# Half-size expert slots in a two-layer mixture of experts: padding to 64 rows, with the weights of two experts in one tile

## The diff under test

Each expert's list is padded to a multiple of 64, so there are at most 23 half tiles (12 tiles) in the first stage and 39 half tiles (20 tiles) in the second; the two halves of a tile may have two experts. `up` runs once for each half, with that half's weights and 64 moving columns. `down` is no longer split by partitions but by output rows: for each half, 64 columns of the hidden activations are stationary on all 128 partitions, the half's down weights move, and the two halves write the two partition halves of one PSUM bank. The first half's down weights are read in place, at an address that TensorE loads from the table; the second half's are copied to a buffer, by VectorE in the first stage and ScalarE in the second. In the first stage, up weights are loaded from HBM for each half tile, and those of expert 0 ahead of the table. In the second stage all up weights are loaded into SBUF before the stage, and ScalarE (first half) and VectorE (second half) copy them to the buffer of each tile. The activation of the first stage is applied for each half, with that half's bias.

```diff
+S2 = P // 2
+NS0 = 2 * T + E - 1
+NS1 = 4 * T + E - 1
-NT0 = T + E - 1
-NT1 = 2 * T + E - 1
+NT0 = (NS0 + 1) // 2
+NT1 = (NS1 + 1) // 2
...
+        w1r = qk[:, 2 * T * D:2 * T * D + E * 3 * F1 // 2]
...
@@ sync
+                if k == 0:
+                    sp.wait_ge(pe_t, 5)
+                    sp.dma_start(w1buf[:, 0, :], a["w1a"][0:P, :]).then_inc(m["w0"], 16)
...
+                    weights(1, 1, None)
+                    sp.wait_ge(m["rows0"], 16)
+                    for j in range(2, WB):
+                        weights(j, j, None)
+                    with sp.Fori(0, (NS0 - WB) // WB) as i:
+                        for b in range(WB):
+                            weights(WB * i + (WB + b), b, WB * i + (b + 1))
...
+                    for e in range(E):
+                        sp.dma_start(w1r[:, e * (3 * F1 // 2):(e + 1) * (3 * F1 // 2)], a["w1b"][e * P:(e + 1) * P, :]
+                                     ).then_inc(w1r_in, 16)
...
@@ tensor, up
-                    for f in range(C // 2):
-                        if inserted and f == 1:
+                    for u in range(halves):
+                        if u == 1 and inserted:
                             rows(*inserted)
                             xt(inserted[0])
...
+                        for f in range(C // 2):
+                            for c in range(3):
+                                for h in range(2):
+                                    half = slice(h * D2, (h + 1) * D2)
...
+                                    last = mm(bank(2 + 2 * (b % 2) + h, P, S2, f * P + u * S2),
+                                              w1buf[half, j, (C // 2 * c + f) * P:(C // 2 * c + f + 1) * P],
+                                              xgT[half, b % 2, c, u * S2:(u + 1) * S2], c == 0, c == 2)
+                        last.then_inc(m["up"], 1)
@@ tensor, down
+                def down(s, b, prior, halves=2):
+                    e = pe.value_load(texpi[k][0:1, bass.ds(2 * s, 1)], min_val=0, max_val=E - 1)
                     pe.wait_ge(m["act"], s + 1)
+                    if k == 0 and halves == 2:
+                        pe.wait_ge(m["out"], s + 1)
                     if prior:
-                        pe.wait_ge(m["y"], s)
+                        pe.wait_ge(m["y"], s - 1)
                     for c in range(C):
-                        for h in range(2):
-                            half = slice(h * D2, (h + 1) * D2)
-                            last = mm(bank(6 + h, P, D), hT[half, b % 2, c, :],
-                                      w2s[half, b % 2, c * D:(c + 1) * D], c == 0, c == C - 1)
+                        for u in range(halves):
+                            part = slice(u * S2, (u + 1) * S2)
+                            last = mm(ps[part, 6 + b % 2, 0:D], hT[:, b % 2, c, part],
+                                      w2s[:, b % 2, c * D:(c + 1) * D] if u else flat[:, bass.ds(e * (C * D) + c * D, D)],
+                                      c == 0, c == C - 1)
...
@@ scalar
+                            for f in range(C):
+                                last = act.activation(hT[:, b, f, u * S2:(u + 1) * S2],
+                                                      bank(2 + 2 * b + f // (C // 2), P, S2, f % (C // 2) * P + u * S2),
+                                                      fn, bias=b1a[:, bass.ds(e * C + f, 1)])
...
+                def expert(s, b):
+
+                    e = act.value_load(texpi[1][0:1, bass.ds(2 * s, 1)], min_val=0, max_val=E - 1)
+                    act.activation(w1buf[:, 2 * b, 0:3 * W], w1r[:, bass.ds(e * (3 * W), 3 * W)], ACT.Copy
+                                   ).then_inc(m["wa"], 1)
+
+                def output(s, b, prior):
+
+                    e = act.value_load(texpi[1][0:1, bass.ds(2 * s + 1, 1)], min_val=0, max_val=E - 1)
                     if prior:
                         act.wait_ge(m["down"], s - 1)
...
+                    act.activation(w2s[:, b, 0:C * D], flat[:, bass.ds(e * (C * D), C * D)], ACT.Copy)
...
@@ vector
-                    v.tensor_tensor(ys[:, b, :], bank(7, P, D), ys[:, b, :], ALU.add).then_inc(m["y"], 1)
...
+                def expert(s, b, prior):
+
+                    W = 3 * F // 2
+                    e = dve.value_load(texpi[1][0:1, bass.ds(2 * s + 1, 1)], min_val=0, max_val=E - 1)
+                    if prior:
+                        dve.wait_ge(m["up"], 2 * s - 2)
+                    v.tensor_copy(w1buf[:, 2 * b + 1, 0:W], w1r[:, bass.ds(e * W, W)]).then_inc(m["wb"], 1)
+
+                def output(s, b, prior):
+
+                    e = dve.value_load(texpi[0][0:1, bass.ds(2 * s + 1, 1)], min_val=0, max_val=E - 1)
+                    if prior:
+                        dve.wait_ge(m["down"], s - 1)
+                    v.tensor_copy(w2s[:, b, 0:C * D], w2a_flat[:, bass.ds(e * (C * D), C * D)]).then_inc(m["out"], 1)
```

More of the change, by code:

```diff
@@ L82 @@
 C_J = C_TRI8 + 2 * E * E
-C_J128 = C_J + NT1
-C_TOK = C_J128 + NT1 * (E - 1)
+C_J64 = C_J + NT1
+C_TOK = C_J64 + 2 * NT1 * (E - 1)
 C_ROW = C_TOK + 4 * T
@@ L114, in constants @@
     c[:, C_J:C_J + NT1] = np.arange(NT1) * P
[L115 removed]
+    c[:, C_J64:C_J64 + 2 * NT1 * (E - 1)] = np.repeat(np.arange(2 * NT1) * S2, E - 1)
     t = np.arange(T)
@@ L269, in build @@
         cnti = sb("cnti", [P, 2, E], I32)
-        texp = sb("texp", [P, NT1])
-        texpi = [sb(f"texpi{k}", [P, NT1], I32) for k in range(2)]
+        texp = sb("texp", [P, 2 * NT1])
+        texpi = [sb(f"texpi{k}", [P, 2 * NT1], I32) for k in range(2)]
         dmp = sb("dmp", [P, 2, NT1])
@@ L442, in build @@
         res_ready = sem("res_ready")
-        half_summed = sem("half_summed")
+        w1r_in = sem("w1r_in")
         ffn = []
@@ L522, in _, with weights @@
                     sp.dma_start(rows_of(xn_rows[k], t), xn[:, t, :]).then_inc(xrow_out, 16)
[L524 to L542, removed]
+                n = (NT0, NT1)[k]
+                if k == 0:
+                    sp.wait_ge(texp_ready, 1)
+                    def weights(j, b, used):
+                        e = sp.value_load(texpi[0][0:1, bass.ds(j, 1)], min_val=0, max_val=E - 1)
+                        if used is not None:
+                            sp.wait_ge(m["up"], used)
+                        sp.dma_start(w1buf[:, b, :], a["w1a"][bass.ds(e * P, P), :]).then_inc(m[f"w{b}"], 16)
+                    weights(1, 1, None)
[5 more added lines that the diff above has]
+                            weights(WB * i + (WB + b), b, WB * i + (b + 1))
+                    for j in range(NS0 // WB * WB, NS0):
+                        weights(j, j % WB, j - WB + 1)
                 sp.wait_ge(m["put0"], 16 * ((n + 1) // 2))
@@ L551, in _ @@
                         sp.dma_start(dst[:, 0, t:t + 2, :], rows_of_two(y_rows[k], t)).then_inc(back[k][t], 16)
+                if k == 0:
+                    for t in range(T):
+                        sp.wait_ge(back[0][t], 16)
+                    for e in range(E):
+                        sp.dma_start(w1r[:, e * (3 * F1 // 2):(e + 1) * (3 * F1 // 2)], a["w1b"][e * P:(e + 1) * P, :]
+                                     ).then_inc(w1r_in, 16)
             for t in (0, 4):
@@ L967, in xt, with up @@
                     last.then_inc(m["xt"], 1)
-                def up(s, b, quarter, prior, following=None, inserted=None):
+                flat = (w2a, w2b)[k][:, :, :, :].rearrange("p e f d -> p (e f d)")
+                def up(s, b, turn, prior, following=None, inserted=None, halves=2):
                     pe.wait_ge(m["xgT"], s + 1)
-                    pe.wait_ge(m[f"w{b}"], (quarter + 1) * 16)
                     if prior:
                         pe.wait_ge(m["act"], s - 1)
-                    for f in range(C // 2):
-                        if inserted and f == 1:
+                    for u in range(halves):
+                        if u == 1 and inserted:
@@ L977, in up @@
                             rows(*inserted)
                             xt(inserted[0])
-                        for c in range(3):
-                            for h in range(2):
-                                half = slice(h * D2, (h + 1) * D2)
[L982 to L986, removed]
@@ L987, in up @@
-                    last.then_inc(m["up"], 1)
-                def down(s, b, prior):
+                        j = 2 * (b % 2) + u
+                        if k == 0:
+                            pe.wait_ge(m[f"w{j}"], (turn + 1) * 16)
+                        else:
+                            pe.wait_ge(m[("wa", "wb")[u]], s + 1)
+                        for f in range(C // 2):
+                            for c in range(3):
+                                for h in range(2):
+                                    half = slice(h * D2, (h + 1) * D2)
+                                    if following and (u, f, c, h) == (halves - 1, C // 2 - 1, 2, 1):
+                                        rows(*following)
```

(122 more changed lines are left out.)

14 lines of the change are left out of this document (4 added, 10 removed).

## The computation

```python
def _L0_ffn_ref(x, Ws, bs, W1, b1, W2, b2):          # E = 8, D = 192, F = 768
    logits = xt @ Ws + bs
    probs = jax.nn.softmax(logits, axis=-1)
    routes = jnp.argmax(probs, axis=-1)
    prob_max = jnp.max(probs, axis=-1)
    h = jax.nn.gelu(jnp.einsum('td,edf->etf', xt, W1) + b1[:, None, :], approximate=False)
    y = jnp.einsum('etf,efd->etd', h, W2) + b2[:, None, :]
    out = jnp.take_along_axis(y, routes[None, :, None], axis=0)[0]
    out = out * prob_max[:, None]
...
# second layer: E = 8, D = 192, F = 512, TOP_K = 2; silu(x @ w1[e].T) @ w2[e].T for both
# chosen experts, summed with the two normalised router probabilities
```

## The kernel as it stood

| | before |
|---|---|
| time, median of 3 runs | 343.32 us (343.28 to 346.62) |
| the profiled execution | 343.86 us, span 342.0 us |
| TensorE matmul busy | 301.1 us (88%) |
| TensorE weight loads busy | 243.6 us (71%) |
| VectorE, ScalarE, GpSimd busy | 187.3, 132.8, 138.5 us |
| chain that ended last | TensorE 69%, VectorE 14%, DMA 10% |

### One profiled run, no edit

One profiled execution on the slowest core, in us unless ns is written; L12 is line 12 of the kernel. 1 busy time (PEld: TensorE's weight loads), 2 busy tenths in 40 slices (PEclk: granted clock), 3 DMA queues, 4 the chain that ended last, 5 costly groups with the idle time before them and its releaser, 6 DMA issues.

```text
span 342.0 us, 8927 instructions
## 1 busy us (share of the span) xinstructions
PE 301.1 (88%) x3281; PEld 243.6 (71%) x3281; DVE 187.3 (55%) x569; ACT 132.8 (39%) x293; POOL 138.5 (41%) x160
## 2 busy tenths in 40 slices
PE   7799999988779999998899999997758999999920
PEld 3784576775369999996388887774327999999910
DVE  6972644484534444442347777665666555555516
ACT  4122222435456666665033333320223444555500
POOL 4771100050474454222344655633024666665320
PEclk9999999999999999999999999999999999999985
DMA  6735995021386666500300000000028767777127
GB/s 192 130 103 183 415 407 135 2 63 32 100 299 198 190 192 191 165 25 24 104 3 0 13 13 13 12 14 23 13 61 257 203 198 197 211 201 199 36 61 250
DMA packets 22567, 43.85 MB, mean 128 GB/s; under 512 B 5012, under 2 KB 13384, under 8 KB 22536
## 3 DMA queue, kind: packets, MB, share of 16 engines
q1 hardware_dynamic: 15352, 33.22, 31.1%
q0 software_dynamic: 4256, 7.92, 8.4%
q10 hardware_dynamic: 2928, 2.29, 2.0%
HBM read 37.32 MB, written 6.10 MB: 127 GB/s over the span
## 4 chain that ended last, share of the span: by engine, by line
PE 69%; DVE 14%; DMA 10%; issue 3%; ACT 1%; POOL 1%; SPq 1%; DVEq 0%; ACTq 0%; POOLq 0%
PE ps L677 65%; PE ps L680 4%; DMA xg<-xn_rows,gid 2%; DMA w2a<-y_rows 2%; DMA w_space<-in_w1a 1%; DMA w2a<-in_low 1%; DMA y_rows<-ys,did 1%; DVE ohr L1726 1%; DMA w_space<-in_w1b 1%; DVE w2b L1461 1%; DVE w_space L1474 1%; DVE w2a L1468 1%; DMA xn<-y_rows 1%; DVE stats L1625 1%; DVE stats L1553 1%
## 5 line engine op out<-in xcount | busy, mean ns | idle before, releaser
L677 PE MATMUL ps<-xgT,w_space 64*128 64x128 f32 x1092 | 70.0, 276 | 3.1 <-DMA w_space<-in_w1a 1.7
L677 PEld LDWEIGHTS ps<-xgT,w_space 64*128 64x128 f32 x1092 | 65.4, 188 | 7.1 <-issue 4.3
L677 PE MATMUL ps<-w_space,hT 64*128 64x192 f32 x728 | 68.1, 328 | 2.6 <-DVE ys L1824 2.6
L677 PEld LDWEIGHTS ps<-w_space,hT 64*128 64x128 f32 x728 | 59.1, 188 | 3.1 <-issue 3.1
L607 POOL DMA_INDIRECT y_rows<-ys,did x38 | 37.4, 983 | 58.8 <-DVE ys L1824 58.5
L599 POOL DMA_INDIRECT xg<-xn_rows,gid x38 | 36.9, 972 | 42.0 <-DVE did L1753 27.7
L677 PE MATMUL ps<-ones 128*128 128x512 bf16 x173 | 42.7, 388 | 1.0 <-DVE ones L1445 1.0
L575 POOL TENSOR_TENSOR rstd<-var_eps,mhalf 128x1 f32<-128x1 f32 (+1 forms) x28 | 16.7, 595 | 50.4 <-DVE var_eps L1559 50.4
L1807 DVE COPY xgT<-ps 128x256 f32<-128x256 f32 x38 | 16.1, 425 | 34.6 <-PE ps L680 32.9
L677 PEld LDWEIGHTS ps<-ones 128*128 128x128 bf16 x173 | 16.6, 102 | 19.1 <-issue 3.4
L1328 ACT ACTIVATE w_space<-w2b 128x768 f32 x23 | 19.4, 844 | 27.7 <-PE ps L677 18.6
(11 more groups left out here) (204 smaller groups left out, 441.9 us busy)
## 6 DMA issues: line engine op xcount, KB each, us to landing
w_space<-in_w1b SPq DMA_DIRECT2D x23, 384.0 KB
w_space<-in_w1a SPq DMA_DIRECT2D x15, 576.0 KB, 3.9
w2a<-in_w2a SPq DMA_DIRECT2D x8, 576.0 KB, 7.3
w2b<-in_w2b SPq DMA_DIRECT2D x8, 384.0 KB, 12.6
xn_rows<-xn SPq DMA_DIRECT2D x16, 96.0 KB, 1.7
region<-bn_rows ACTq DMA_DIRECT2D x2, 384.0 KB, 4.3
b2a<-in_b2a SPq DMA_DIRECT2D x1, 768.0 KB, 14.3
w2a<-y_rows SPq DMA_DIRECT2D x4, 192.0 KB, 4.2
```

Source lines behind the costliest of these rows:

```text
L677: return nc.tensor.matmul(o, l, r, start=start, stop=stop)
```

## Expected

TensorE, which never rests in either expert stage, was taken as the bound, with weight loads limiting up: 343 + 10 + 18 - 5 + 3 = 369 us, taken as 367, range 349 to 383.

## On the chip

Change in run time: +9.2%.

The changed kernel takes 378.53 us (373.31 to 378.80, 4 runs) against 343.77 us in the runs beside it: a ratio of 1.0923, 95% interval 1.0851 to 1.0994. The profiled execution took 378.61 us, span 376.8 us.

What follows compares the result with a forecast made beforehand.

Steps and rivals of the forecast that it cites:

- A half tile's up costs what a tile's cost: Up in both stages: with 64 columns loads are the limit; a half tile takes 2.0 us (first stage), 1.35 us (second).
- First stage +10 us and second stage +18: Both expert stages: first 72 us against 62, second 82 us against 64, from up run once per half tile.
- 23 tiles of 2.79 us: Second stage before the change: read as running from 261.09 to 325.33 us, 23 tiles of 2.79 us each.
- Register loads should hide, 0.1 us leaks from each: TensorE before each of 32 downs: register loads hide in its queue; an estimated 0.1 us leaked from each adds 3 us.
- 5 us off in all: Stage starts and end: resident up weights, first expert's early load and no halves' sum in the way save 5 us.
- the part for the resident weights, 2.5 us: Second stage's start: resident up weights take the load ending at 260.96 us off it, saving about 2.5 us.
- The other side: Up in both stages: 64-column matmuls hide their loads, half tiles take half as long, 317 us; faster by over 1% 0.12.

## Review

### Why the prediction was right, and where it was off

The main cause of the slower kernel, shown: the up projection runs once per half tile, and a half tile costs as much as a whole one did, because up already ran at a pace that its stationary columns set, the pace of its weight loads. In the changed kernel a 64-column up instruction takes 56.5 ns, as a 128-column one did before. With up alone cut into two 64-column runs in the kernel before, it took 403.2 us instead of 346.8. With up alone put back to one run per tile, and everything else of the change kept, the kernel took 332.2 us. The changed kernel took 378.5 us, and 369.9 us where its clock was kept up in the first stage, so the second set of loads and instructions costs about 38 us and the lower clock about 9. The rest of the change, with its fewer rows, pays: 332.2 us is 10 to 15 us below the kernel before beside it. The second set of loads costs about three times that.

Point by point:

- "A half tile's up costs what a tile's cost" was read from eight matmuls of 8 moving columns that ran 0.111 us apart, and from pairs of up matmuls 0.112 us apart. Right: 2.04 us per half tile in the first stage (foretold 2.02), 1.37 in the second (1.35). That it is the load and not a fixed cost per instruction was assumed there. That no fixed cost of 56 ns exists was shown afterwards, where up instructions with half the stationary columns ran 31 to 33 ns apart instead of 56.5, in stretches of equal width. The loads are the reading that fits both; the load and the width of the product, which are narrowed together, were not tried apart.
- The Trainium skill (TensorE: Matmul & The Clock Gate, section LDWEIGHTS) says that a load's time goes with the stationary columns and not with the partitions. The trace agrees for the partitions: loads of 32, 64 and 96 partitions by 128 columns took 183, 188 and 191 ns in the kernel before. For the columns it agrees in direction only: loads of 128 partitions by 64 columns took 137 ns in the changed kernel, more than half of 188. The loads of the transposes do not fit: 64 partitions by 128 columns took 138 ns in the kernel before.
- First stage +10 us and second stage +18, before 5 us of savings and 3 us of gaps: right. By their tiles the stages grew by 11.5 x 6.39 - 15 x 4.13 = 11.5 us and 19.5 x 4.40 - 23 x 2.92 = 18.6 us, 30 together where 31 were summed with the gaps. From the first up to the last output the first stage, at undisturbed clock, went from 67.5 to 75.5 us, +8.0, and the second from 70.1 to 86.8, +16.7.
- "23 tiles of 2.79 us" in the second stage before was misread: the stretch it was taken from starts with the second tile, and its 22 tiles take 2.92 us each. It cost the sum little: with 2.92, and 2.92 - 1.35 = 1.57 us for all but up, the stage grows by 39 x 1.35 + 20 x 1.57 - 23 x 2.92 = 16.9 us, where 18 were taken.
- "Register loads should hide, 0.1 us leaks from each": undersized, and no row stood behind the 0.1. Tiles came out at 6.39 and 4.40 us where, with the misreading put right, 6.15 and 4.27 were summed; with 11.5 and 19.5 tiles that is 5.3 us, where 3 were allowed. About 0.1 us of each tile is the gap ahead of down; which part of it is the register load was not tried alone.
- "5 us off in all": right as a whole. TensorE's waits for up weights at the stages' starts (1.65 and 0.83 us) and for the sum of the halves at their ends (1.66 and 0.94 us) are gone, 5.1 us together. But the part for the resident weights, 2.5 us, was misread: the load that ends at 260.96 us held up the second tile, by 0.83 us, and not the start of the stage.
- The stretch between the stages, which the sum left as it was but for that load, became 1.0 us longer. The first up started 0.6 us sooner behind the gather, but from the reading back of the first stage's rows to the gather it took 89.5 us where it took 88.1 before. The clock was 0.5 from 252 to 258 us in it; a kernel with the change that kept its clock there (the one with narrower loads in equal widths) took 88.1 us as well.
- The term that was missing: the clock. The first ups ran at 0.5 of it for 20 us. With the pause ahead of them filled by matmuls, the clock stayed at 1.00, the first stage took 75.5 instead of 85.0 us and the kernel 369.9 instead of 378.5. Without this term the sum of 369 us (given as 367) is met. That it is met so closely is in part luck: gaps 2.3 us too small stand against 1.8 us for half a tile in each stage that was counted but is not run. With the clock the time came near the upper end of the range, 349 to 383; it is the width of the range that holds it, and not a term for the clock.
- The other side, 317 us if 64-column matmuls hid their loads, did not happen. The kernel with one up per tile came to 332.2 us; but it waited 5.4 us for weights from HBM in the first stage, where 576 KB per half tile are still moved.

What stays open: why the clock fell behind a pause that the kernel before had too, and why it fell again ahead of the second stage. The length of the pause alone does not decide: it was 1.62 us in the kernel before, which kept its clock, 1.82 us in the changed kernel, which did not, and 1.89 us in the kernel with narrower loads in equal widths, which kept it with four more filler matmuls behind the pause.

### What to carry to other kernels

Padding to smaller slots saves rows, but with the weights stationary the cost of an expert's slot is its weight loads as soon as the moving columns take no longer than the load. Look up the pace of loads in the trace (here 0.111 us from load to load for 128 fp32 columns) and compare it with the matmul's pace before the slots are cut. If the pace of the loads and that of the instructions agree already, halving the moving columns halves nothing. Price a change of the tiling on the engine that never rests, then look at its clock in the new trace, for its loss may come on top.

### What the runs showed of the hardware that was not expected

- Matmuls with 128 stationary columns in one half of the array beside matmuls with 64 in the other took about 135 ns each (one up, at full clock), where 64 beside 64 took 31 to 33 ns and 128 beside 128 took 56.5 ns.
- A change of width between groups also cost: wide instructions, in groups between narrow ones, took about 74 ns instead of 56.5 in the run with equal widths side by side.
- In the run with mixed widths the granted clock was 0.51 to 0.59, taken over stretches of 40 us, for 160 us although TensorE had an instruction in flight all the time; in the kernel with the change it was 0.5 from 94.4 to 114.9 us, likewise with TensorE busy nearly throughout, and rose at the start of the up behind the first down projection. A busy row of the profile doesn't say that the clock is full.
- In the run with equal widths side by side the time from the start of the transposes to down grew from 0.22 to 0.57 us in the second stage (0.37 in the first), with no releaser in the profile. Its cause was not tried.
